# Attention, then a mixture of experts on one core: result banks released earlier, and three lists moved by a step or two at the first expert

## The edit

The change rewrites the order of work between the end of half 1's selection and step 7 of expert 0.

```diff
 def index_step(e):
-    return 8 if is_first(e) else 6
+    return 7 if is_first(e) else 6
 def turn_step(e):
-    return 4 if is_first(e) else 1
+    return 5 if is_first(e) else 1
...
# POOL: the wait for the stored rows and settled += 1 stand ahead of the first gathers (were behind them)
# PE
 for n in range(5, 8):
     second_half(n)
-    keep_warm(bank[4], 3)
+    if n < 7:
+        keep_warm(bank[4], 3)
...
 for k in range(KC):
     first_turn(k, False)
+keep_warm(bank[4], 4)
 pe.wait_ge(first_hi, KC)
 first_high(0, False)
 first_high(1, False)
 count(1, 0, 8)
 count(1, 1, 8)
+pe.wait_ge(gathered[0], gathered_rows(0, 0))
+for k in range(KC):
+    first_turn(k, True)
 first_low(0, False)
 first_low(1, False)
 raise_floor(1, 8)
-pe.wait_ge(gathered[0], gathered_rows(0, 0))
-for k in range(KC):
-    first_turn(k, True)
-second_half(9)
 pe.wait_ge(x_hi, KC)
 first_high(0, True)
 first_high(1, True)
 first_low(0, True).then_inc(ff1_done, 1)
 first_low(1, True).then_inc(ff1_done, 1)
+second_half(9)
...
 # expert(e), step s, on PE
+    turned_late = is_first(e) and s == turn_step(e) + 1
+    if s == 1 and is_first(e): rank_first(1)      # was at s == 0, behind ff1
+    if s == 2 and is_first(e): list_first(1)      # was at s == 1, behind ff1
+    if s == 4 and is_first(e): rank_rest()        # was at s == 3, behind ff1
+    if turned_late:
+        turn_rows(1, 1, 3)
+        list_expert(1)
+        ff2(s, s, e, last)
     ff1(s + 2, ...)
+    if turned_late:
+        continue
...
# DVE
 first_rest(0, False)
 first_rest(1, False)
+for j in range(3):
+    w2_rest(j, j)
 keep_reached(1, 8)
 w1_rest(6, 6)
+first_rest(0, True)
+first_rest(1, True)
+dve.sem_inc(y_ready, NL)          # was behind token_rows(1)
 candidates(1, 9)
 compare(1, 0, 9)
 compare(1, 1, 9)
 w1_rest(7, 7)
 keep_reached(1, 9)
-first_rest(0, True)
-first_rest(1, True)
+split_h(0, 0)
 take_floor(1, 2 * ROUNDS, last_bits)
 whole_floor(1)
 mask_rows(1)
 sum_rows(1)
-w2_rest(0, 0)
-split_h(0, 0)
+split_h(1, 1)
 place_rows(1)
...
 token_rows(1)
-dve.sem_inc(y_ready, NL)
-for j in range(1, 4): w2_rest(j, j)
-split_h(1, 1); w2_rest(4, 4); own_rows(1); w2_rest(5, 5); index_rows(1); w2_rest(6, 6)
+for j in range(3, 7): w2_rest(j, j)
 # expert(e), step s, on DVE
+    s == 1: own_rows(1), index_rows(1) ahead of mark_rest
+    s == 2: the scan of mark_rest (was at s == 1);  prob_column(1) at s == 6 (was 5)
```

More of the change, by code:

```diff
@@ L603, in _ @@
                     pool.memset(base_first[at, h:h + 1], float((h * HB + b) * T)).then_inc(own_set, 1)
+            for h in range(2):
+                pool.wait_ge(rows_stored[h], 16 * (NG // 2))
+            pool.sem_inc(settled, 1)
             for g in range(NU):
@@ L624, in expert @@
                     pool.sem_inc(settled, 1)
-            for h in range(2):
-                pool.wait_ge(rows_stored[h], 16 * (NG // 2))
-            pool.sem_inc(settled, 1)
             run_experts(pool, expert)
@@ L1162, in expert @@
                         break
+                    turned_late = is_first(e) and s == turn_step(e) + 1
+                    if s == 1 and is_first(e):
+                        rank_first(1)
+                    if s == 2 and is_first(e):
+                        list_first(1)
+                    if s == 4 and is_first(e):
+                        rank_rest()
+                    if turned_late:
+                        turn_rows(1, 1, 3)
+                        list_expert(1)
+                        ff2(s, s, e, last)
                     if s + 2 < steps:
@@ L1171, in expert @@
                         turn_rows(1, k, 2 * NU * e + 2 + k)
[L1172 to L1177, removed]
                     if s == next_step(e) and not last:
@@ L1674, in mark_rest, with sum_rest @@
                                           [P, E - 1, B, TC]), op).then_inc(masks, 1)
+            def sum_rest():
                 dve.wait_ge(masks, 2)
@@ L1704, in place_rest @@
                 dve.tensor_scalar(slots(slot_of), slots(slot_any), SL - 1, None, ALU.bitwise_and).then_inc(block_ready, 1)
-            dve.sem_inc(y_ready, NL)
-            for j in range(1, 4):
+            for j in range(3, 7):
                 w2_rest(j, j)
[L1709 to L1714, removed]
             def expert(e, last):
@@ L1720, in expert @@
                     if s == 1 and is_first(e):
+                        own_rows(1)
+                        index_rows(1)
                         mark_rest()
+                    if s == 2 and is_first(e):
+                        sum_rest()
                     if s in (turn_step(e), turn_step(e) + 1):
@@ L1730, in expert @@
                         prob_column(0, e)
-                    if s == 5:
+                    if s == 5 and not is_first(e) or s == 6 and is_first(e):
                         dve.wait_ge(gathered[1], gathered_rows(1, e))
```

## The program it belongs to

```python
x = x + xattn(layernorm(x), ctx)        # x (4, 1024, 256), ctx (4, 64, 256): q, k, v, softmax over 64
x = x + ffn(layernorm(x))
# ffn, per batch: probs = softmax(xn @ gate_w) over 8 experts
top_p, top_idx = top_k(probs_et, 256)   # each expert takes its 256 best tokens of each batch
h = gelu(xn[top_idx] @ w1[e]);  y = (h @ w2[e]) * top_p
out = zeros.at[top_idx].add(y)          # scatter-add of every expert's rows
```

## Where the time went without the edit

| | |
|---|---|
| runs | 478.6, 477.8, 477.34 us |
| profiled execution, its own time | 477.21 us |
| its span in the trace | 475.5 us |
| busy share of the span | PE 94%, DVE 67%, ACT 45%, POOL 43% |
| PE in the chain that ended last | 88% of the span |

### Profiler output for the unedited kernel

How to read it: one execution, slowest core, us unless ns; L and a number is a source line. 1 busy time by engine, 2 the same in 40 slices (tenths; PEclk the granted TensorE clock), 3 DMA queues, 4 the chain that set the end, 5 groups by cost and what they waited for, 6 DMA issues and landing times.

```text
span 475.5 us, 8222 instructions
## 1 busy us (share of the span) xinstructions
PE 445.1 (94%) x2585; PEld 375.3 (79%) x2585; DVE 318.4 (67%) x830; ACT 212.3 (45%) x524; POOL 204.9 (43%) x230
## 2 busy tenths in 40 slices
PE   8999455799999999999999999999999999999993
PEld 7887333688788888888888888888888888888993
DVE  4798989696677467746774676567656756674541
ACT  2488994213454245324533452345244524442331
POOL 5544503030575282528252815381538154814252
PEclk9999755799999999999999999999999999999998
DMA  8984862015256251715181518150815081503142
GB/s 277 361 282 160 295 276 104 23 46 178 50 87 187 47 80 46 201 40 78 38 215 29 78 34 220 32 76 28 221 34 78 23 221 40 75 20 46 13 49 30
DMA packets 35671, 52.51 MB, mean 110 GB/s; under 512 B 3009, under 2 KB 28994, under 8 KB 35138
## 3 DMA queue, kind: packets, MB, share of 16 engines
q1 hardware_dynamic: 22946, 34.89, 21.9%
q0 software_dynamic: 12288, 17.08, 20.8%
q10 hardware_dynamic: 416, 0.27, 0.2%
HBM read 35.17 MB, written 16.92 MB: 110 GB/s over the span
## 4 chain that ended last, share of the span: by engine, by line
PE 88%; DVE 6%; issue 2%; ACT 1%; POOL 1%; DMA 1%; POOLq 0%; DVEq 0%
PE bank L1053 36%; PE wide L1070 23%; PE wide L1074 12%; PE bank L821 3%; PE bank L882 3%; PE wide L907 3%; PE wide L1065 2%; DVE over L1333 2%; PE bank L943 2%; DVE x_all L1241 1%; PE bank L1028 1%; PE bank L826 1%; PE bank L1110 1%; DVE cand L1344 1%; DMA xg<-xn_rows,gidx 1%
## 5 line engine op out<-in xcount | busy, mean ns | idle before, releaser
L1070 PE MATMUL wide<-w2both,hhi 128*128 128x512 f32 x480 | 176.4, 401 | 1.4 <-DVEq L1706 1.4
L587 POOL DMA_INDIRECT out_dram<-ysb,sidx x64 | 107.0, 1672 | 104.5 <-DVE ysb L1519 79.3
L759 ACT ACTIVATE hraw<-bank 128x512 f32<-128x512 f32 (+1 forms) x136 | 77.6, 571 | 136.8 <-PE bank L1053 134.7
L1074 PE MATMUL wide<-w2both,hlo 128*128 128x256 f32 x480 | 134.5, 280 | 0.0
L579 POOL DMA_INDIRECT xg<-xn_rows,gidx x64 | 68.2, 1065 | 136.0 <-issue 97.3
L1505 DVE CAST hhi<-hraw 128x512 fp32r<-128x512 f32 (+1 forms) x136 | 57.9, 426 | 75.1 <-ACT hraw L759 75.0
L1070 PEld LDWEIGHTS wide<-w2both,hhi 128*128 128x128 f32 x480 | 90.6, 189 | 20.6 <-issue 1.5
L1507 DVE TENSOR_TENSOR hlo<-hraw,hhi 128x512 fp32r<-128x512 f32 (+1 forms) x136 | 89.9, 661 | 4.7
L1074 PEld LDWEIGHTS wide<-w2both,hlo 128*128 128x128 f32 x480 | 90.4, 188 | 3.4
L1053 PE MATMUL bank<-xlo,w1hi 128*128 128x512 f32 (+1 forms) x268 | 80.6, 382 | 0.0
L1053 PE MATMUL bank<-xhi,w1hi 128*128 128x512 f32 (+1 forms) x268 | 80.0, 380 | 0.5 <-ACT hraw L759 0.5
(11 more groups left out here) (198 smaller groups left out, 436.4 us busy)
## 6 DMA issues: line engine op xcount, KB each, us to landing
raw<-in_w_dram SPq DMA_DIRECT2D x16, 1024.0 KB, 7.5
xn_rows<-x_all SPq DMA_DIRECT2D x4, 1060.0 KB, 4.2
x_all<-in_x_dram SPq DMA_DIRECT2D x8, 512.0 KB, 10.3
raw<-in_x_turned_dram SPq DMA_DIRECT2D x8, 512.0 KB, 9.2
out_dram<-x_all SPq DMA_DIRECT2D x8, 512.0 KB, 4.6
xg<-xn_rows,gidx POOLq DMA_INDIRECT x64, 2.9
out_dram<-ysb,sidx POOLq DMA_INDIRECT x64, 4.3
ctxT<-in_ctx_turned_dram ACTq DMA_DIRECT2D x1, 256.0 KB, 3.5
```

The lines of the kernel that those rows point to most:

```text
L587: pool.indirect_dma_start(out=out_rows, out_offset=at, in_=ysb[g][:, i, :], in_offset=None, compute_op=ALU.add).then_inc(rows_added, 16)
L759: act.activation(hraw[s % 2][:, 0:width], bank[s % 2][:, 0:width], ACT.Gelu).then_inc(gelu_done, 1)
L1070: return pe.matmul(y[:, 0:2 * C], hhi[s % 4][:, at], w2both[:, j].rearrange("p a d -> p (a d)"), start=(j == 0), stop=(j == HC - 1), skip_ ...
L1074: return pe.matmul(y[:, 0:C], hlo[s % 4][:, at], w2hi[:, j, :], start=False, stop=False, skip_group_check=True)
```

## A guess before measuring

PE never rests from the seam on, but the chain beside it (second list, gather, weight load) was taken to decide. 1.2 + 1.0 = 2.2 us saved put the time between 475.0 and 475.6: 475.4 us, range 474.2 to 476.8.

## On the chip

The edit saved 0.77% of the run time.

The changed kernel takes **474.02 us** (median of six executions) where the kernel before takes 477.76 beside it: ratio **0.9923, 95% interval 0.9904 to 0.9943**, 3.7 us less. Five of the six took 473.02 to 475.26 us, and the sixth, 490.82 us, ran in a slower state of the chip, which all ratios here leave out. Forecast were 475.4 us and a range from 474.2 to 476.8. The profiled execution took 473.02 us.

What follows compares the result with a forecast made beforehand.

Steps and rivals of the forecast that it cites:

- The seam: From the first turns up to `ff1(2)`: that product starts at 91.05 instead of 92.18, 1.1 us won.
- The banks: Before `ff2(0)`: the 1.44 us wait goes through an earlier `y_ready`, and `ff2(0)` starts 2.85 us earlier.
- The second list: DVE's list for the second group: gidx ready at 99.05 instead of 99.50, bounds 98.5 and 101.
- The step to expert 1: Turn of step 11: list written after split 8, so PE's 0.99 us wait goes whole, 3.5 us in hand.
- The 0.25 of wait: `turn_rows` of step 6 waits about 0.25 us for `xlo`, inside the slack that the weights leave.
- Gather and weights: Gather to load (7.2 us) and load to ACT's first part (9.35) stay; 1.2 us of the 2.85 survive.
- the forecast wait of 1.2 us: Before `ff2(8)`: a new PE wait of about 1.2 us for the fourth bank, released by `add_halves`.
- The early clock: Rival, 22%: PE unbroken from 83.2 brings its clock up at 87.0, giving 474.8 us.
- the load takes all of the seam's gain: Rival, 18%: gidx comes 0 to 0.7 us late, gain only 1.7 to 1.0 us, 476.4 in the middle.
- the list falls behind: Rival, 7%: the second list slips a step and a half, gidx at 103.25, giving 479.8 us.
- the banks were never the wait: Rival, counted with the 18% one: only the 0.99 us at step 11 goes, 476.8 us.
- my own sign: Sign that the prediction is wrong: PE's clock is up before 87.5.

Runs made afterwards that it cites:

- after_again: The changed kernel, unchanged, run again for a second trace and time: 474.13 us, ratio 0.9915.
- b_banks: The kernel before with only the result banks' release (`y_ready`) moved up behind the second `xlo`: 477.35 us, ratio 0.9988.
- b_index: The kernel before with only expert 1's row numbers written at step 7 instead of 8: 476.32 us, ratio 0.9973.
- a_noindex: The changed kernel with expert 1's row numbers put back to step 8: 475.01 us, ratio 0.9955.
- a_fetchin2: The changed kernel with 61 idle-place semaphore increments and 34 opening matmuls made 68, to put an instruction packet inside the weight load: 475.1 us, ratio 0.9943.
- a_warmback: The changed kernel with the warm transposes put back to their old place: 474.24 us, ratio 0.9937.
- a_twoloads: The changed kernel with a separate semaphore for each weight load, so `w1` parts don't wait for `w2`: 473.27 us, ratio 0.9922.
- before_again: The kernel before, unchanged, run again for a second trace: 477.2 us in a single execution.
- b_shift: The kernel before with 64 semaphore increments added on PE ahead of the first selection round: 481.42 us, ratio 1.0078.
- b_fetchout: The kernel before with 61 semaphore increments where PE idles, to move the instruction packet out of the load: 477.54 us, ratio 1.0002.

## Looking back

### Why the prediction was right, and where it was wrong

**The seam** was right within 0.3 us: turns ahead of the low parts, `ff1(2)` 1.4 earlier where 1.1 was forecast. The 0.3 beyond it goes with this execution's clock, which rose at 87.25: in after_again, where it rose near 89 as in before, `ff1(2)` starts at 91.23 and the first count at 54.66, so 1.1 earlier by the same reckoning. **The banks** were right: no bracket at `ff2(0)`, 3.05 earlier for 2.85 (2.75 in after_again, at 92.71). b_banks adds what the forecast didn't price: without DVE's reordering the wait only moves to `ff2(1)`. **The second list** was right: 0.6 for 0.45, and what follows the list caps the gain, as forecast. **The step to expert 1** was right: the 0.99 goes whole (b_index, a_noindex). The 0.25 of wait that it names at step 6 does not come: PE's timeline after has no bracket between `ff1(2)` and `ff2(8)`. No run takes the reordered seam, or the parts of the change that the prediction put at nothing (POOL's wait, the scan, `prob_column`), by themselves.

**The step that failed is "Gather and weights"**, in the sentence that both distances "are moved, not changed", with its term of 9.35 us from the load to ACT's first part. The prediction gave no reason why this time should stay. It measured 7.96, and 7.9 to 8.2 in every trace without an instruction packet in the load's bulk. From that came the new wait of 0.16 us instead of 1.2, `ff1(11)` 2.25 earlier instead of 1.2, and a sum of 3.4 us at the turn instead of 2.2. (From `ff2(0)` to `ff1(11)` the lead still shrinks from 3.05 to 2.25; 0.16 of that is the bracket, and the rest was not followed.) The mechanism (weights, then `gelu(9)`, then `add_halves`, then the fourth bank) was right; a_fetchin2, where the load has the assumed length, shows it at the forecast place: a wait of 1.51 for the forecast 1.2, and 475.1 us for the forecast 475.4.

The range failed with it. Both its ends were made with the 9.35 of a single load. The other loads of that trace gave no shorter bound. The page has a median over all sixteen:

```profile
raw<-in_w_dram SPq DMA_DIRECT2D x16, 1024.0 KB, 7.5
```

But this is the middle of two kinds. For the first load of a pair (L506) and the second (L507) of the kernel before, the views by line have:

```profile
DMA to landing us min/median/max: 5.1/5.2/5.4
```

```profile
DMA to landing us min/median/max: 8.9/9.9/11.2
```

ACT waits for the second, which is issued some 0.4 us after the first, and no second load of the seven took less than this one's 8.9. That 7.5 and 0.4 make the 7.9 which came out is luck. What could be read ahead of the run was the tail: 1.4 us of one engine behind the bulk, with an instruction packet just before it. Taking that off 9.35 gives 7.95 as a lower bound; with it the forecast wait of 1.2 us would have had 0 as its other bound, and the range a lower end 1.2 us deeper.

**The rivals.** The early clock, 22%, is not what brought the gain: the granted clock rose at 87.25 in the profiled execution, but near 89 in after_again, as in before, and the load's gain is there all the same (load 7.88 us; the turn of step 11 at 126.87, so 2.9 us earlier if its first count, 0.17 later than in before, is allowed for); and a_warmback, with the transposes where they were, is as fast within what can be told. In the profiled execution the earlier rise was worth about the 0.3 us at the seam that stand above. The row of the first:

```profile
87.00:87.50 0.50, 0.50 (x5) 0.72 0.00 0
87.50:88.00 0.50, 0.50 (x6) 1.00 0.00 0
```

By my own sign (up before 87.5) the first of these rows alone would have spoken for the rival; across executions the rise lies anywhere from 86.4 to 93.3 (a_twoloads, b_banks), so one trace can't decide it. That the four added transposes change nothing agrees with the rule that the prediction took from the Trainium skill, "TensorE: Matmul & The Clock Gate", Part 4 (the rise at 89.0 with them in after_again and without them in a_warmback), but does not prove it. That the load takes all of the seam's gain, 18%, and that the list falls behind, 7%, were wrong: gidx came 0.6 us earlier. That the banks were never the wait was wrong for the change, where `ff2(0)` gains 3.05 us, though b_banks alone (ratio 0.9988, not to be told from nothing) looks just like it.

Of the 3.7 us, the profiled execution has 3.4 at the turn of step 11; over the four traces of the changed kernel, each with its own lead at the first count taken off, it is 2.9 to 3.4. From that turn to the end of the span both kernels take the same, 345.6 to 346.0 us in six traces. What is left, 0.3 to 0.8, is no more than the interval of the 3.7 (2.7 to 4.6) allows, and no run separates it.

### What to carry to other kernels

- The time that a transfer took in one trace holds its neighbours too, and a change that moves work may move these. Before writing "moved, not changed", look at the transfer's last microsecond: a DMA share of one sixteenth that goes on after the bulk says that one engine was late, and the table of queues for that stretch shows what else there was to carry. Set the bound by taking that tail off. A median over transfers of two kinds (7.5 here, of 5.2 and 9.9) is the time of neither.
- A shorter transfer is worth its length only where it is what ends last: the same 1.2 to 1.3 us were worth nothing that could be told in the kernel before and about 1.3 in the changed one.
- A wait that is taken away alone can come back one step later (1.44 became 0.80); what stands behind it in the queue of the engine that is late next has to be moved with it.

### What the runs showed of the hardware

- **One packet of instructions made this pair of weight loads 1.25 us longer.** With it inside, the two loads of 1 MB took 9.35, 9.30, 8.93, 9.43 and 9.38 us from SP's issue to ACT's first part; without it 7.96, 7.88, 8.14, 8.03, 8.00, 8.16, 8.03 and 8.05 (means 9.28 and 8.03). The packet occupies one engine for 0.9 to 2.0 us (0.5 to 1.0% of 16 engines over 12 us). PE itself shows no stall at it: in the kernel before it is busy for 0.50 of each 0.50 us from 113.0 to 116.5. The second load of expert 2, which no run aimed at, shows the same: 10.7 to 11.5 us from issue to landing in the nine traces where a packet falls 2.7 to 7.9 us behind the pair's start, 9.9 to 10.6 in the seven where it falls near an end or not at all. The Trainium skill, "Runtime: NRT & Kernel Launch", section "Instruction fetch mechanics", says that instructions come in blocks of 16 KiB over a DMA queue of the sequencer's own and that the cost is "mostly hidden". The size and the queue agree (1 packet, 0.02 MB, q8); hidden it is from PE, not from a load that shares the engine.
- Queue q8 carries PE's instructions, as far as the runs show: with 61 more of them in the kernel before, its packets at 62, 79, 113 and 122 us came at 57, 73, 96 and 115, while those of the other instruction queue, q14, stayed at 57, 65, 96 and 163. Why the change itself moved the packet by ten us (113.5 to 103.5) isn't settled: one of the early packets lies at 33 us in one trace of the changed kernel and at 41 in another, and with PE's list as in before the packet in the load started at 113.6, 113.4, 108.3 and 108.6 (before, before_again, b_index, b_banks). In all four traces of the changed kernel it lay at 101 to 105, ahead of the load.
- 64 semaphore increments on PE, one after the other, took 0.15 us each: in b_shift they start at 48.0 to 57.6, the first of them still beside the last products of the attention (49.90 and 0.61), and the first count follows at 57.75. At that price the 28 ahead of the first count in b_fetchout take about 4.2 us; as they too begin beside those products, PE's idle time there stays 3.62 us, where it was 3.71.
